# Local attention: keys by position, and the two heads of a pair in two row halves of PE

**Profile.** The page is one execution under the profiler, slowest core; times in us unless marked ns, Lnnn a source line. Parts: engine busy times, 40 slices in busy tenths (PEclk is TensorE's granted clock), DMA queues, the critical chain, the costliest instruction groups (busy, mean ns, idle before and its releaser), DMA issues. The chain is left out here.

```text
span 609.9 us, 14218 instructions; the slowest of 8 cores (589.4 to 609.9 us)
## 1 busy us (share of the span) xinstructions
PE 534.8 (88%) x5088; PEld 392.4 (64%) x5088; DVE 479.4 (79%) x1085; ACT 416.1 (68%) x795; POOL 286.9 (47%) x232
## 2 busy tenths in 40 slices
PE   0569599999999559999999997899999999999984
PEld 0245256556665337877788775677887777887773
DVE  5747276667662879999999878999999999898852
ACT  1752365555556157888889878687898888898773
POOL 9345130000000686647776438767665777544610
PEclk9986688888888679999999999999999999999997
DMA  4059730000000032232432530353222622141220
GB/s 116 0 123 174 246 112 1 1 2 1 2 1 0 1 94 67 64 92 71 105 77 77 146 89 2 105 147 102 72 71 71 178 71 70 44 123 49 72 71 9
DMA packets 24148, 44.47 MB, mean 73 GB/s; under 512 B 4752, under 2 KB 9248, under 8 KB 23696
## 3 DMA queue, kind: packets, MB, share of 16 engines
q1 hardware_dynamic: 22672, 41.89, 25.6%
q0 software_dynamic: 688, 1.41, 1.7%
q10 hardware_dynamic: 720, 0.26, 0.2%
HBM read 19.30 MB, written 0.13 MB: 32 GB/s over the span
## 5 line engine op out<-in xcount | busy, mean ns | idle before, releaser
L793 POOL TENSOR_TENSOR rotn<-rot,rnorm 128x512 f32<-128x512 f32 x82 | 84.8, 1044 | 82.1 <-ACT rnorm L1019 70.3
L467 DVE TENSOR_REDUCE part<-ps_ring 128x1 f32<-128x512 f32 x128 | 81.9, 685 | 31.9 <-PE ps_ring L548 31.2
L518 ACT ACTIVATE prob<-ps_exp 128x1024 f32<-128x1024 f32 x64 | 65.4, 1024 | 44.5 <-PE ps_exp L567 44.3
L776 POOL TENSOR_TENSOR tab<-rope_sb,scales 128x256 f32<-128x256 f32 x21 | 19.5, 927 | 118.0 <-POOLq L388 111.7
L789 POOL TENSOR_TENSOR rot<-rot 128x512 f32<-128x512 f32 x42 | 53.5, 1275 | 43.0 <-DVE rot L859 43.0
L548 PE MATMUL ps_ring<-ks,qs 128*128 128x512 f32 x128 | 55.4, 524 | 3.3 <-DMA ks<-w_lo 2.7
L991 ACT ACTIVATE kT<-turns 64x512 f32<-64x512 f32 x84 | 49.5, 589 | 9.7 <-PE turns L1098 8.6
L577 PE MATMUL ps_o<-prob,vs 128*32 128x256 f32 x512 | 47.7, 450 | 7.7 <-ACT prob L518 7.7
L1098 PE MATMUL turns<-ident,rotn 128*128 128x128 f32 x328 | 47.6, 278 | 6.1 <-POOL rotn L793 3.6
L1109 PE MATMUL qvp<-w_hi,x_hi 128*128 128x512 f32 x82 | 40.4, 493 | 13.3 <-issue 7.0
L784 POOL TENSOR_TENSOR rot<-rot 128x512 f32<-128x512 f32 x40 | 50.1, 1274 | 0.0
(11 more groups left out here) (159 smaller groups left out, 1310.2 us busy)
## 6 DMA issues: line engine op xcount, KB each, us to landing
vwin<-vtile SPq DMA_DIRECT2D x120, 128.0 KB, 2.4
w_raw<-in_lqkv SPq DMA_DIRECT2D x18, 512.0 KB, 4.5
vwin<-vtile SPq DMA_DIRECT2D x80, 64.0 KB, 2.0
wo_sb<-in_lwo SPq DMA_DIRECT2D x6, 512.0 KB, 7.3
w_sb<-in_lw SPq DMA_DIRECT2D x6, 384.0 KB, 8.0
ks<-w_hi SPq DMA_DIRECT2D x8, 256.0 KB, 4.6
w_sb<-in_lw SPq DMA_DIRECT2D x6, 192.0 KB, 8.0
xin<-in_x_all SPq DMA_DIRECT2D x4, 256.0 KB, 7.5
```

What stands on the lines that cost most here:

```text
L467: dve.tensor_reduce(part[:, h % 2, t, c + k:c + k + 1], ps_ring[:, n % RING, :], AX.X, ALU.max).then_inc(v_ring, 1)
L518: act.activation(prob[:, w % PSLOTS], ps_exp[:, w % 2], ACT.Exp, scale=GD ** -0.5).then_inc(a_exp, 1)
L793: pool.tensor_tensor(rotn[:, part, HEADS[h]], rot[:, part, HEADS[h]], rnorm[:, part, HEADS[h]].unsqueeze(2).broadcast_to([P, PAIRS, HD]), ...
```

**Starting point.**

| | before |
|---|---|
| time, median of 3 runs | 598.77 us (598.5 to 602.96) |
| span of the profiled execution, slowest core | 609.9 us |
| spans of its 8 cores | 589.4 to 609.9 us |
| PE busy, share of the span | 534.8 us, 88% |
| DVE busy | 479.4 us, 79% |
| ACT busy | 416.1 us, 68% |
| POOL busy | 286.9 us, 47% |

**Reference program.**

```python
def local_attention(q, k, v):        # 16 heads of 64, windows of w = 32 queries
    bq = q.reshape(b, h, nw, w, d)
    ...
    bk2, bv2 = (look(bk), look(bv))  # each window with the one before it: 64 keys
    ...
    sim = jnp.einsum('bhwie,bhwje->bhwij', bq, bk2) * QK_SCALE
    sim = jnp.where(mask, -jnp.finfo(sim.dtype).max, sim)
    attn = jax.nn.softmax(sim, -1)
    out = jnp.einsum('bhwij,bhwje->bhwie', attn, bv2)

for i in range(DEPTH):               # DEPTH = 6
    x = attn_layer(shift_tokens(x), Wqkv[i], q_scale[i], k_scale[i], Wo[i]) + x
    x = ffn_layer(shift_tokens(x), ln_g[i], ln_b[i], W1[i], b1[i], W2[i], b2[i]) + x
```

**Patch.** The rope tables take the position in the whole buffer, so that keys keep their scale in all steps of a layer; `kT` holds them by position and `carry_keys` is dropped. The zeros in `kT` and `vwin` are dropped with their two memsets. Each score matmul and each output matmul now contracts 64 rows of one head (of one key set) and streams 64 columns; the two heads of a pair use the two row halves of PE and write to two PSUM banks. Both banks are filled in one loop, so that `scores` and `outputs` are one stage each in place of two halves, with one semaphore. The stage lists are changed to suit. The weights are laid out on the host for the new order of heads.

```diff
-        kT = sb("kT", [P, PAIRS, 2, WIN + P])
+        kT = sb("kT", [P, PAIRS, BUF])
-        vwin = sb("vwin", [P, NWIN, 2, PAIRS, HD])
+        vwin = sb("vwin", [P, NWIN, PAIRS, HD])
...
-                    pool.memset(vwin[:], 0.0).then_inc(g_memset, 1)
...
-                dve.memset(kT[:], 0.0).then_inc(v_const, 1)
...
             def maxima(n, h):
-                dve.wait_ge(p_s[h], at(n))
+                dve.wait_ge(p_s, at(n))
...
-            def divide(n, h):
-                dve.wait_ge(p_pv[h], at(n))
-                dve.wait_ge(v_rden[h], at(n))
...
+            def divide(n, r):
+                dve.wait_ge(p_pv, at(n))
+                for h in BOTH:
+                    dve.wait_ge(v_rden[h], at(n))
+                need(dve, p_ot[r], at(n - 1))
+                dve.tensor_tensor(on[:, r], turns[:, r, :].rearrange("p (h d) -> p h d", d=HD),
+                                  rden[:].rearrange("p (q r) -> p q r", r=2)[:, :, r].unsqueeze(2).broadcast_to([P, PAIRS, HD]),
+                                  ALU.mult).then_inc(v_on[r], 1)
...
-            def carry_keys(n, h):
-
-                need(act, p_s[h], at(n - 1))
-                need(act, a_kT[h], kv(n - 1))
-                act.wait_ge(v_const, 3)
-                act.activation(kT[:, PAIR[h], :, 0:WIN], kT[:, PAIR[h], :, P:P + WIN], ACT.Copy,
-                               scale=cscale[:, 0:1]).then_inc(a_carry[h], 1)
-
             def save_kT(n, h):
+
+                l, t = WORK[n]
                 act.wait_ge(p_tk[h], kv(n))
-                act.wait_ge(v_const, 3)
-                act.wait_ge(a_carry[h], kv(n))
-                for s in BOTH:
-                    rows = slice(s * HD, (s + 1) * HD)
-                    last = copy(kT[rows, PAIR[h], s, WIN:WIN + P], turns[rows, h, :].rearrange("p (q t) -> p q t", t=P))
-                last.then_inc(a_kT[h], 1)
+                if (l - 1, t) in WORK:
+                    act.wait_ge(p_s, at(WORK.index((l - 1, min(t + 1, BUFT - 1)))))
+                copy(kT[:, PAIR[h], t * P:(t + 1) * P],
+                     turns[:, h, :].rearrange("p (q t) -> p q t", t=P)).then_inc(a_kT[h], 1)
...
-            def scores(n, h):
-
-                pe.wait_ge(a_qT[h], at(n))
-                pe.wait_ge(a_kT[h], kv(n))
-                pe.wait_ge(v_rotk[h], kv(n))
-                pe.wait_ge(v_const, 7)
-                m = mask_b[:, 0 if WORK[n][1] == LAST_BEFORE + 1 else 1, :].unsqueeze(1).broadcast_to([P, PAIRS, KEYS])
-                pe.matmul(ks[:, h, :].rearrange("p (h k) -> p h k", k=KEYS), ident_b[:], m, start=True, stop=False,
-                          skip_group_check=True)
-                for p in range(PAIRS // 2):
+            def scores(n):
+
+                t = WORK[n][1]
+                for h in BOTH:
+                    pe.wait_ge(a_qT[h], at(n))
+                    pe.wait_ge(a_kT[h], kv(n))
+                    pe.wait_ge(v_rotk[h], kv(n))
+                pe.wait_ge(v_const, 6)
+                m = mask_b[:, 0 if t == LAST_BEFORE + 1 else 1, :].unsqueeze(1).broadcast_to([P, PAIRS, KEYS])
+                for s in BOTH:
+                    pe.matmul(ks[:, s, :].rearrange("p (h k) -> p h k", k=KEYS), ident_b[:], m, start=True, stop=False,
+                              skip_group_check=True)
+                for q in range(PAIRS):
                     for c in windows(n):
                         rows = slice(c * WIN, (c + 1) * WIN)
-                        last = pe.matmul(ks[rows, h, p * P:(p + 1) * P], qT[:, h * (PAIRS // 2) + p, rows],
-                                         kT[:, h * (PAIRS // 2) + p, :, c * WIN:c * WIN + KEYS], start=False, stop=True,
-                                         skip_group_check=True)
-                last.then_inc(p_s[h], 1)
+                        first = t * P + (c - 1) * WIN
+                        for s in BOTH:
+                            dims = slice(s * HD, (s + 1) * HD)
+                            last = pe.matmul(ks[rows, s, q * KEYS:(q + 1) * KEYS], qT[dims, q, rows],
+                                             kT[dims, q, first:first + KEYS], start=False, stop=True, skip_group_check=True)
+                last.then_inc(p_s, 1)
...
-            def outputs(n, h):
-                pe.wait_ge(a_pT[h], at(n))
+            def outputs(n):
+                for h in BOTH:
+                    pe.wait_ge(a_pT[h], at(n))
+                    pe.wait_ge(a_kT[h], kv(n))
                 pe.wait_ge(vmoved, at(n) * (VMOVES * 16))
-                pe.wait_ge(a_kT[h], kv(n))
-                for p in range(PAIRS // 2):
+                for q in range(PAIRS):
                     for c in windows(n):
                         rows = slice(c * WIN, (c + 1) * WIN)
-                        q = h * (PAIRS // 2) + p
-                        last = pe.matmul(turns[rows, h, p * P:(p + 1) * P], pT[:, q, rows], vwin[:, c, :, q, :],
-                                         start=True, stop=True, skip_group_check=True)
-                last.then_inc(p_pv[h], 1)
+                        for r in BOTH:
+                            keys = slice(r * KEYS, (r + 1) * KEYS)
+                            last = pe.matmul(turns[rows, r, q * HD:(q + 1) * HD], pT[keys, q, rows], vwin[keys, c, q, :],
+                                             start=True, stop=True, skip_group_check=True)
+                last.then_inc(p_pv, 1)
...
-                 (gelu, None, 3, fed), (carry_keys, 0, 1, kv), (carry_keys, 1, 1, kv), (save_v, 1, 1, kv),
+                 (gelu, None, 3, fed), (save_v, 1, 1, kv),
...
-                 (turn_keys, 1, 1, kv), (scores, 0, 1, at), (centered, None, 2, fed), (scores, 1, 1, at),
+                 (turn_keys, 1, 1, kv), (centered, None, 2, fed), (scores, None, 1, at),
                  (variance, None, 2, fed), (keys, 0, 0, kv), (turn_probabilities, 0, 1, at), (keys, 1, 0, kv),
-                 (turn_probabilities, 1, 1, at), (outputs, 0, 1, at), (gates, None, 2, fed), (ungated, None, 2, fed),
-                 (outputs, 1, 1, at), (values, 1, 0, kv), (down, None, 2, fed), (values, 0, 0, kv),
+                 (turn_probabilities, 1, 1, at), (gates, None, 2, fed), (ungated, None, 2, fed),
+                 (outputs, None, 1, at), (values, 1, 0, kv), (down, None, 2, fed), (values, 0, 0, kv),
```

More of the change, by code:

```diff
@@ L83, in build @@
 def build(nc, x_all, x_own, wv, wk, wq, wo, bo, lqkv, lqs, lks, lwo, lg, lb, lw1, lb1, lw2, lb2,
-          rope, carry_scale, mask, keep_col, eye, rowsel, out):
+          rope, mask, keep_col, eye, rowsel, out):
     with ExitStack() as persistent:
@@ L104, in build @@
             "rope_sb": keep("rope_sb", [P, BUFT, 4, HD]),
-            "cscale": keep("cscale", [P, 1]),
             "mask_f": keep("mask_f", [P, 2, KEYS]),
@@ L108, in build @@
         }
-        sources = {"gcol": lg, "bcol": lb, "b2col": lb2, "b1col": lb1, "rope_sb": rope, "cscale": carry_scale,
+        sources = {"gcol": lg, "bcol": lb, "b2col": lb2, "b1col": lb1, "rope_sb": rope,
                    "mask_f": mask, "keepcol": keep_col}
@@ L621, in stage_d @@
             "w_split_lo"))
-        scales, gcol, bcol, b2col, b1col, rope_sb, cscale, mask_f, keepcol = (params[n] for n in (
-            "scales", "gcol", "bcol", "b2col", "b1col", "rope_sb", "cscale", "mask_f", "keepcol"))
+        scales, gcol, bcol, b2col, b1col, rope_sb, mask_f, keepcol = (params[n] for n in (
+            "scales", "gcol", "bcol", "b2col", "b1col", "rope_sb", "mask_f", "keepcol"))
         mask_b = sb("mask_b", [P, 2, KEYS], BF16)
@@ L651, in stage_d @@
         pT = sb("pT", [P, PAIRS, P])
-        on = sb("on", [P, NH, HD])
+        on = sb("on", [P, 2, PAIRS, HD])
         oT = sb("oT", [P, PAIRS, P])
@@ L668, in stage_d @@
         vmoved, g_memset, v_const = sem("vmoved"), sem("g_memset"), sem("v_const")
-        (p_q, p_k, p_v, p_tk, p_tq, p_s, p_pt, p_pv, p_ot) = (
-            pair(f"p_{n}") for n in ("q", "k", "v", "tk", "tq", "s", "pt", "pv", "ot"))
+        (p_q, p_k, p_v, p_tk, p_tq, p_pt, p_ot) = (
+            pair(f"p_{n}") for n in ("q", "k", "v", "tk", "tq", "pt", "ot"))
+        p_s, p_pv = sem("p_s"), sem("p_pvD")
         p_wo, p_mu, p_var, p_gate, p_a, p_w2 = (sem(f"p_{n}") for n in ("wo", "mu", "var", "gate", "a", "w2"))
-        (a_sqq, a_sqk, a_v, a_carry, a_kT, a_qT, a_exp, a_pT, a_oT) = (
-            pair(f"a_{n}") for n in ("sqq", "sqk", "v", "carry", "kT", "qT", "exp", "pT", "oT"))
+        (a_sqq, a_sqk, a_v, a_kT, a_qT, a_exp, a_pT, a_oT) = (
+            pair(f"a_{n}") for n in ("sqq", "sqk", "v", "kT", "qT", "exp", "pT", "oT"))
         a_lnk, a_lnq, a_nk, a_nq, a_ysq, a_lnv, a_rstd, a_gelu = (
@@ L728, in move_v @@
                     sp.wait_ge(a_v[s], kv(n))
-                    need(sp, p_pv[s], at(n - 1))
+                need(sp, p_pv, at(n - 1))
                 cur, prev = vtile[:, n % 4, :], vtile[:, (n + 3) % 4, :]
@@ L733, in move_v @@
                     row = s * KEYS
```

(66 more changed lines are left out.)

**Predicted.** DVE was taken to bound the layers. Maxima starting about 1.2 us later over some 20 steps cost 24 us, less 9 us for shorter waits and dropped memsets, giving 614 us, likely between 599 and 630.

**Outcome.** Run time went up by 7.6%.

The changed kernel takes 646.1 us against 598.96 us, both as medians of 5 runs beside each other: 1.076 times as long, with an interval of 1.072 to 1.080. It is slower, as forecast, but by 47 us where 15 us were forecast, and outside the range. In some executions the cores of one die are granted a lower clock and take longer; the ratios are of undisturbed executions, and where a profiled one was disturbed its rows are taken from a stretch at full clock or from an undisturbed core.

What follows compares the result with a forecast made beforehand.

Steps and rivals of the forecast that it cites:

- DVE sets the pace and loses the moment at which it gets the scores: In the layers' steady stretch DVE, busy 65.98 of 70 us, bounds the kernel; scores would reach it later.
- The maxima start 1.2 us later in a step: Before each step's maxima: residual, signalling 0.1, centering 0.33, masks twice 0.31, scores 1.1, 0.1 to DVE; about 1.2 us later.
- 9 of these 24 us come back, from waits of DVE elsewhere that shorten and from the dropped memsets: Estimated 9 us credit against 24 us over some 20 steps: shorter DVE waits elsewhere, two large memsets dropped at the start.
- The chain of passes within a tile counts and not the number issued: In PE's score groups, 16 and 32 matmuls taking about 1.07 us meant chain length sets time; 0.85 to 1.2 us forecast.
- PE gains some 1.7 us per step: In scores and outputs, PE work falls some 1.7 us per step, little of it reaching the end.

**Why the change is slower, and where the prediction failed.**

The main cause is the new order and its waits. The maxima of a step now wait for both halves of the scores, and these start only behind the centering, which needs a residual of DVE itself, and behind the second half of the keys. DVE goes through a fixed list, has nothing else to do there, and was 94% busy in the steady stretch before. With only this order and these waits put into the old kernel, its matmuls untouched, it took 634.4 us against 599.2 us: 35 us of the 47. DVE's idle time ahead of the maxima rose there by 38.7 us. The second cause is the number of instructions: with the old order and each score and output matmul cut in two, the kernel took 612.3 us, 13 us more. From the other side it agrees: the changed kernel with its scores begun before the centering, on the first half of the keys, was some 22 us faster, and without half of its score and output matmuls 12 us faster, though at a lower granted clock.

35 and 13 make 48, and 47 were measured; that the two simply add up is not shown, and the agreement is in part chance. From the maxima of the first step to those of the last, in the mean of the eight cores, the old kernel took 355.9 us, the order alone 388.7, the number alone 366.2 and the changed kernel 405.8. So 33 and 10 us stand against 50, and 7 us belong to neither. An earlier start covers most of them: without the two memsets (3.5 us of GpSimd and 2.2 us of DVE) the first maxima come 22.0 to 22.6 us after the first operation of GpSimd in the layers, where it was 26.5 to 27.6 us.

The forecast of 15 us was a later start of 1.2 us in each of some 20 steps, 24 us, less 9 us that were to come back, with nothing for the number of instructions. Its direction was right, and all three terms failed. Point by point:

- *DVE sets the pace and loses the moment at which it gets the scores.* Right. Its idle time ahead of the maxima went from 15.0 to 57.8 us, over 20 steps.
- *The maxima start 1.2 us later in a step.* Too small. In a step without a pause DVE idled 2.23 us where it was 0.50 us, 1.7 us more. Two terms were short: from the start of the centering to the masks 0.73 us where 0.33 was taken (PE stood 0.24 us in between), and the scores 1.48 us where 1.1 was taken.
- *9 of these 24 us come back, from waits of DVE elsewhere that shorten and from the dropped memsets.* This failed. Something did come back: the start above, and 7 us in one small operation of DVE behind the maxima (`clamped`, 14.8 us in all before, 7.6 us after). But DVE's other waits, which were to shorten, grew from 20 to 33 us between the first and the last maxima (mean of the cores): ahead of the gated product (the hidden product of the feed-forward) from 7.9 to 15.5 us, and ahead of the division, which now waits for all outputs, 5.1 us that were not there before. Steps without a pause in the scores took about 20.7 us where they took 18.4, more than the hole alone explains. The order alone does not make this, since with it these waits came to 23 us; with half of the new matmuls, and no pause, they came to 38 us. Why they grew stays open.
- *The chain of passes within a tile counts and not the number issued.* This is the step that failed outright: the number was put at nothing, because two groups of 16 and 32 matmuls took the same 1.07 us. It held no further. In the new form 64 matmuls in one row half took 1.10 us and 128 in both 1.48 us, with chains of the same length in every tile. And twice as many matmuls made 59 instruction blocks of 16 KB for PE in place of 42, and the dense groups ran into the end of what had been loaded. PE stopped 13 times inside a group of scores or outputs, for 17.5 us together from start to start, each time a whole number of 256 records behind the last, and went on 2.2 to 3.0 us after a block was asked for. None of the three kernels with 42 blocks (the old one, the old one in the new order, the changed one with half of these matmuls) shows one such pause; the old order with these matmuls cut in two, which has 59, shows seven.
- *PE gains some 1.7 us per step.* About 0.5 us in scores (1.48 us for both halves, where it was twice 1.01), and as much in outputs, and no run shows any of it at the end.

The Trainium skill, in "Runtime: NRT & Kernel Launch", section "Instruction fetch mechanics", says that instruction streams are refilled in blocks of 16 KiB, 256 instructions, and that crossing a block's boundary is "mostly hidden". This trace agrees with the size (59 blocks, 0.97 MB, and pauses whole multiples of 256 records apart). The second part holds for most blocks here, and not in dense groups: in the kernels with 42 blocks none stops a group of scores or outputs, and in the changed kernel 13 of the 59 do.

What stays open: the order was tried as a whole, so that the share of the outputs and of the division in the 35 us was not measured apart; DVE waited only 0.9 us for PE ahead of the division there, so that it looks small. The granted clock over 420 to 490 us fell to 0.93, from 1.00; what that costs was not isolated. It did not make the 35 us, since the old kernel in the new order held 1.00 there. It may have a part in the 7 us that neither cause covers and in the longer waits elsewhere: the changed kernel with half of its score and output matmuls had the longest of these waits and a clock of 0.93 in the same stretch.

**What to carry to other kernels.**

Where an engine with a fixed list is nearly full, look at what it gets first and when: merging two halves into one denser group saves work on the producer and makes the consumer wait for the whole, and that can cost many times the saving. Count instructions as well as passes: a group of many tiny matmuls can outrun its instruction supply, and this shows as idle time put down to "issue" inside a group, ending a nearly fixed time after a block on the instruction queue (2.2 to 3.1 us here) and coming back at multiples of 256 records. Before a group is merged, try the order alone in the old kernel.

**What the runs showed of the hardware that was not expected.**

- PE can stop in the middle of a group with all data ready: 1.56 us idle after the 125th of 128 matmuls, up to 2.3 us in the old kernel with its matmuls cut in two, and over all kernels it went on 2.2 to 3.1 us after an instruction block was asked for, always at a multiple of 256 records from the pause before.
- The two row halves of PE do not run wholly beside each other here: 64 matmuls in one row half took 1.10 us, 128 in both halves 1.48 us. The Trainium skill, in "TensorEngine Tiling (Array Packing)", section "Tiling Modes", says that tiles operate independently; by these two groups that holds for the greater part only. Whether the row halves hold each other up, or the issue of twice as many matmuls does, no run separates.
- The granted clock fell behind some of the pauses. Windows of 5 us of the changed kernel (the last three numbers of a row: granted clock, DMA share, GB/s):

```profile
425.00:430.00 5.00, 4.66 (x37) 4.09 (x35) 4.87 (x13) 3.55 (x8) 4.60 (x5) 1.00 0.45 120
430.00:435.00 5.00, 3.11 (x134) 2.09 (x134) 0.93 (x2) 0.59 (x2) 3.73 (x3) 1.00 0.36 95
435.00:440.00 5.00, 3.99 (x16) 3.31 (x17) 4.87 (x12) 3.60 (x9) 2.04 (x2) 0.66 0.00 0
```

PE was idle from 432.64 to 434.20 and again for 1.09 us before 436.01; then the clock was 0.66 on the mean, a part of the time at 1.2 GHz, and a 512-column projection matmul took 0.80 us that takes 0.50 us at full clock. It did not fall behind each pause: after the one that ended at 322.88 it was 1.00 from 318 to 350 us. Nor does it need one: the kernel with half of the score and output matmuls had no pause, and 0.90 to 0.93 in four stretches of the layers (225 to 560 us).
